# Attention with a feed-forward layer: the loop over the three middle head groups written out

**Trace summary.** One profiled execution on the slowest core, in us unless ns is written; L12 is line 12 of the kernel. 1 busy time (PEld: TensorE's weight loads), 2 busy tenths in 40 slices (PEclk: granted clock), 3 DMA queues, 4 the chain that ended last, 5 costly groups with the idle time before them and its releaser, 6 DMA issues.

```text
span 1517.4 us, 28460 instructions
## 1 busy us (share of the span) xinstructions
PE 1446.4 (95%) x8516; PEld 1212.3 (80%) x8516; DVE 1099.7 (72%) x2740; ACT 976.5 (64%) x2350; POOL 502.3 (33%) x624
## 2 busy tenths in 40 slices
PE   5999999999899999999899999999999999998998
PEld 5788878878688888878788888878788888877886
DVE  6787777776677777776677777776787777777555
ACT  5576667666576667766566766766566666665443
POOL 3543333322543332322443332322543332420000
PEclk9999999999999999999999999999999999999999
DMA  4000000000000000000000000000000000001000
GB/s 115 15 2 1 1 2 1 1 1 23 16 2 1 1 2 1 1 1 22 17 2 1 1 2 1 1 1 1 21 1 1 1 1 1 1 1 39 6 23 28
DMA packets 13598, 13.64 MB, mean 9 GB/s; under 512 B 2432, under 2 KB 12160, under 8 KB 13440
## 3 DMA queue, kind: packets, MB, share of 16 engines
q1 hardware_dynamic: 11536, 11.60, 2.5%
q10 hardware_dynamic: 1904, 0.14, 0.1%
HBM read 9.64 MB, written 2.10 MB: 8 GB/s over the span
## 4 chain that ended last, share of the span: by engine, by line
PE 86%; DVE 6%; ACT 4%; issue 2%; POOL 1%; DMA 0%; ACTq 0%; DVEq 0%; POOLq 0%; SPq 0%
PE slot L885 38%; PE outT L885 23%; PE tslot L958 15%; PE tslot L885 8%; DVE outT_lo L803 2%; ACT outT_hi L637 1%; PE slot L887 1%; ACT probs_odd L624 1%; ACT pT_hi L632 1%; DVE block_max L774 1%; PE tslot L937 1%; DVE bn L728 1%; DVE pT_lo L798 0%; DMA x<-in_L_attn_x_dram 0%; DVE probs_even L735 0%
## 5 line engine op out<-in xcount | busy, mean ns | idle before, releaser
L798 DVE TENSOR_TENSOR pT_lo<-tslot,pT_hi 128x512 fp32r<-128x512 f32 x544 | 374.4, 689 | 195.6 <-ACT pT_hi L632 192.5
L632 ACT ACTIVATE pT_hi<-tslot 128x512 fp32r<-128x512 f32 x544 | 326.2, 600 | 214.0 <-PE tslot L958 213.7
L774 DVE TENSOR_REDUCE block_max<-slot 128x1 f32<-128x512 f32 (+3 forms) x640 | 365.0, 603 | 56.1 <-PE slot L885 52.8
L540 POOL TENSOR_SCALAR probs_odd<-probs_odd,row_inv 128x256 f32<-128x256 f32 (+8 forms) x156 | 164.3, 1058 | 378.7 <-DVE row_inv L701 378.6
L540 POOL TENSOR_SCALAR probs_even<-probs_even,row_inv 128x384 f32<-128x384 f32 (+11 forms) x152 | 149.8, 989 | 337.4 <-DVE row_inv L701 337.3
L885 PE MATMUL slot<-kT_hi,qT_lo 128*128 128x512 f32 (+2 forms) x640 | 255.7, 400 | 0.0
L885 PE MATMUL outT<-pT_hi,v_hi 128*128 128x512 f32 x544 | 250.5, 460 | 2.1 <-DVE pT_lo L798 2.1
L885 PE MATMUL slot<-kT_hi,qT_hi 128*128 128x512 f32 (+2 forms) x640 | 241.0, 377 | 9.5 <-ACT probs_even L624 4.8
L624 ACT ACTIVATE probs_odd<-slot,bias,q_scale 128x512 f32<-128x512 f32 (+1 forms) x320 | 236.8, 742 | 15.1 <-DVE scaled_max L787 14.6
L624 ACT ACTIVATE probs_even<-slot,bias,q_scale 128x512 f32<-128x512 f32 (+2 forms) x320 | 222.1, 699 | 26.1 <-DVE scaled_max L787 25.0
L885 PE MATMUL slot<-kT_lo,qT_hi 128*128 128x512 f32 (+2 forms) x640 | 234.7, 367 | 0.0
(11 more groups left out here) (117 smaller groups left out, 2498.7 us busy)
## 6 DMA issues: line engine op xcount, KB each, us to landing
x<-in_L_attn_x_dram SPq DMA_DIRECT2D x4, 512.0 KB, 7.1
w_raw<-in_L_attn_Wq_dram SPq DMA_DIRECT2D x4, 512.0 KB, 4.0
w_raw<-in_L_attn_Wo_dram SPq DMA_DIRECT2D x4, 512.0 KB, 3.8
out_dram<-x SPq DMA_DIRECT2D x16, 128.0 KB, 1.7
w_raw<-in_L_ffn_down_w_dram SPq DMA_DIRECT2D x1, 704.0 KB, 4.1
probs_even<-in_L_ffn_gate_w_dram SPq DMA_DIRECT2D x1, 640.0 KB, 4.4
probs_even<-in_L_ffn_up_w_dram SPq DMA_DIRECT2D x1, 640.0 KB, 5.6
w_raw<-in_L_attn_Wk_dram SPq DMA_DIRECT2D x4, 128.0 KB, 2.2
```

The costliest lines, as they stand in the source:

```text
L540: nc.gpsimd.tensor_scalar(row, row, row_inv[:, i % 2, h:h + 1], 1.0, ALU.mult, ALU.mult).then_inc(probs_ready, 1)
L632: nc.scalar.activation(pT_hi[:, n % PBUFS, :], bank[:, :], ACT.Copy).then_inc(t_hi, 1)
L774: nc.vector.tensor_reduce(block_max[:, a, h, b:b + 1], bank[:, 0:blocks[b][1]], AX.X, ALU.max).then_inc(max_done, 1)
L798: nc.vector.tensor_tensor(pT_lo[:, n % PBUFS, :], bank[:, :], pT_hi[:, n % PBUFS, :].bitcast(fp32), ALU.subtract).then_inc(t_free, 1)
```

**Timings so far.**

| | before |
|---|---|
| time, median of 3 runs | 1519.03 us (1518.82 to 1520.26) |
| span of the profiled execution | 1517.4 us |
| instructions executed | 28460 |
| TensorE matmul busy | 1446.4 us (95%) |
| VectorE busy | 1099.7 us (72%) |
| ScalarE busy | 976.5 us (64%) |
| GpSimd busy | 502.3 us (33%) |
| instruction transfers, two queues | 1.21 MB and 0.69 MB |

**Reference program.**

```python
def reference(x, Wq, Wk, Wv, Wo, gq, gk, gate_w, up_w, down_w, gate_s, up_s, down_s):
    n = layernorm(x)
    q = rms_norm((n @ Wq).reshape(1, 2048, 16, 128), gq)
    k = rms_norm((n @ Wk).reshape(1, 2048, 4, 128), gk)
    v = (n @ Wv).reshape(1, 2048, 4, 128)
    k, v = jnp.repeat(k, 4, axis=2), jnp.repeat(v, 4, axis=2)
    attn = jnp.einsum('bqhd,bkhd->bhqk', q, k) * 128 ** -0.5
    attn = softmax(jnp.where(causal, attn, -jnp.inf))
    x = x + jnp.einsum('bhqk,bkhd->bqhd', attn, v).reshape(1, 2048, 2048) @ Wo
    n = layernorm(x)[0]
    h = silu((n @ gate_w.T) * gate_s) * ((n @ up_w.T) * up_s)
    return x + (h @ down_w.T) * down_s
```

**Modification.** On each of the five engines the hardware loop over the middle groups becomes a Python loop: the code of the middle part is emitted three times, with `g` a number, and no register, jump or computed wait value is left in it. The steps, their order and the tiles stay, and so do the loops of the feed-forward part. On the queue that issues the weight loads, their offsets become constants as well.

```diff
             load_kvq(0)
             load_o(0)
-            with sp.Fori(0, GROUPS - 1) as g:
+            for g in range(GROUPS - 1):
 
                 sp.wait_ge(w_split, 3 * g + 3)
                 load_kvq(g + 1)
...
             run(first, -1)
-            with pool.Fori(0, GROUPS - 1) as g:
+            for g in range(GROUPS - 1):
                 run(middle, g)
             run(final, GROUPS - 1)
...
-            with act.Fori(0, GROUPS - 1) as g:
+            for g in range(GROUPS - 1):
                 run(middle, g)
...
-            with dve.Fori(0, GROUPS - 1) as g:
+            for g in range(GROUPS - 1):
                 run(middle, g)
...
             pe.wait_ge(consts, 4)
             run(first, -1)
-            with pe.Fori(0, GROUPS - 1) as g:
+            for g in range(GROUPS - 1):
                 run(middle, g)
             run(final, GROUPS - 1)
```

**After the run.** Run time went down by 0.51%.

The changed kernel takes 1511.82 us (median of 4 runs, 1509.58 to 1512.98) against 1518.93 us before (4 runs, 1518.82 to 1520.26): 7.1 us less, ratio 0.9949 with a 95% interval of 0.9935 to 0.9963. The profiled execution has a span of 1511.2 us.

A forecast was written before the change was run, and what follows sets the result against it. The prediction took TensorE to bound the kernel throughout, its matmuls busy 95% of the span. Two loop edges of 3.00 us each gave 1519.03 - 6.0 = 1513.0 us, with a range of 1510.5 to 1516.5 us.

The forecast's parts named there:

- TensorE's own jump back at the two edges of its loop: Two idle TensorE stretches before a projection matmul, at most 2.1 us each, 4.2 us in all, were taken as the backward jumps.
- The sum, 6.0 us for two edges: Output projection to 384-key scores: 16.41 us at a loop edge less 13.41 at the exit, 3.00 us saved per edge.
- the rest of the two groups: Inside the loop body, constant waits should bring nearly nothing more, as TensorE is the limit there.
- a stop costs more than its own length: Behind each jump, 3.00 us lost against 2.08 idle, as matmuls ran at a lower clock, partly swallowed by a ScalarE wait.
- constant waits bring nearly nothing by themselves: In the body, nearly no gain: TensorE matmuls have the same mean durations in looped groups and the last one.
- the longer program fetches no more: Instruction transfers should not grow, since the looped body seemed to be fetched anew on every pass already.
- the feared stops: TensorE's queue runs dry in the longer program: ten stops of 2.1 us, near 1534 us; slower by over 0.2%: chance 0.07.
- 67 bytes per instruction: Whole kernel before: 1.90 MB of transfers for 28460 executed instructions, suggesting the looped body is fetched on every pass.

**Why the prediction was right.**

**The main cause is TensorE's own jump back at the two edges of its loop.** TensorE bounds the kernel, and at each edge it stood still for 2.08 us that ended with nothing but its own next instruction (the profile's "issue"). With the loop put back on TensorE alone, all other engines written out, the stops came back (2.47 and 2.35 us) and the kernel took 1517.9 us, the time before within 0.1%; with TensorE alone written out and the loops kept on the other four engines it took 1512.52 us, against 1511.82 us for the whole change and 1518.57 to 1518.93 us for the kernel before.

**The sum, 6.0 us for two edges, was right and a little small: 7.1 us was measured.** It came from a comparison inside the old trace: from the last output-projection matmul of a group to the scores over 384 keys TensorE took 16.41 us at the second loop edge and 13.41 us at the exit into the last group, whose code is straight. Two steps of it were mis-sized. The exit was not free of the loop: written out on all engines the same steps take 13.13 us, and with the loops kept on all engines but TensorE they still take 13.42 us at that place (1070.72 - 1057.30), but 13.14 us with the loop on TensorE alone, so some 0.28 us of the old exit came from the loops of the other engines. The edges therefore gave 3.17 and 3.28 us, 6.45 us in all. The other 0.73 us come from the rest of the two groups, 0.36 us each, which the forecast had put at nearly nothing; straight code with computed waits has 0.50 and 0.63 us more there than with constants, which points to the waits.

**That a stop costs more than its own length was right.** Of the 3.2 us of an edge 2.08 are the stop. The matmuls behind it ran at a lower granted clock: in 3 us behind the old second edge it was 0.51 of full speed, and 11 matmuls began there; at the same steps after the change it is 1.00, and 18 begin, which are the two levels of 1.2 and 2.4 GHz. Part is given back: the wait for ScalarE's exponentials that follows is 1.33 us now and was 1.22 and 1.10 us.

**That constant waits bring nearly nothing by themselves was right.** Straight code in which every wait of the middle groups compares with a computed value executes 3581 instructions more and took 1511.7 us, no more than the changed kernel. Its middle groups are 0.28 and 0.42 us longer in the trace, which three groups would make about 1 us by estimate, less than the runs scatter. So the constants in the waits are a side effect; nearly all of the time came from the jumps that went with them.

**That the longer program fetches no more was right, and the feared stops did not come.** The instruction transfers fell from 1.90 to 1.52 MB. Straight code with computed waits, which executes about as many instructions as the kernel before (28398 against 28460), moved 1.76 MB (1.15 and 0.61), so the loop did fetch its body anew on every pass, as the forecast supposed from its 67 bytes per instruction. No new stop of TensorE that ends with issue is in the list of waits; the way to a slower kernel that the forecast named, TensorE's queue running dry for ten stops of 2.1 us, did not happen. One stop of 1.52 us that ends with issue, which the forecast does not mention, stands in the last group of both kernels, at 1376.30 us before and 1367.79 us after; no transfer of TensorE's instructions begins between 1357 and 1386 us in the kernel before, so it is of another kind.

**The stop goes with a fetch of the loop's code.** At each of the four stops seen, two in the kernel before and two with the loop on TensorE alone, one transfer of TensorE's instructions begins just before the last matmul of the pass and takes 1.0 to 1.4 us, the longer stops with the longer transfers, and the next matmul starts 1.5 to 1.7 us after its end. Loop control alone costs nothing that the trace shows: with each copy in a loop of one pass, which has the jumps but never goes back, the kernel took 1511.16 us. A jump back over a short body costs nothing either: in the feed-forward loop, with 309 instructions of TensorE in a pass (144 of them matmuls), no instructions are fetched in the 60 us around its two jumps back, and the trace shows no idle time of TensorE. A pass of the middle loop has 4380 instructions on TensorE, of them 1960 matmuls and as many weight loads; both lengths are counted in the trace of the kernel before. The Trainium skill, in "Runtime: NRT & Kernel Launch", section "Instruction fetch mechanics", says that a taken branch to code outside "the current 2-page window" of instructions has to wait until that code is fetched, and that TensorE's instruction memory holds 2048 instructions. The traces agree: 4380 instructions back is a fetch and a stop of 2.08 us, 309 back is neither. Where the limit lies between the two lengths was not tried.

**What to carry to other kernels.**

Where the engine that sets the time runs a hardware loop, look at its idle time at the loop edge that ends with issue; price the edge by the same steps where they run in straight code, from one marker well before to one well behind, since the clock and the next wait change the figure. The engine's own instruction queue tells whether the jump fetches: look for a transfer that begins at the edge. Here writing out that engine alone brought nearly all of the gain (1512.52 us against 1511.82 us), and the loops of the other engines could stay. The loop with a short body, that of the feed-forward part, showed neither a fetch nor a stop that writing it out could save.

**What was not expected of the hardware.**

Some 3600 more instructions for computed waits cost 0.28 and 0.42 us in two groups of 338 us by the trace, by estimate about 1 us in three, and nothing that the medians show. And the length of a stop follows the fetch in it: 2.08 us where the transfer took 0.99 and 1.06 us, 2.47 and 2.35 us where it took 1.38 and about 1.3 us.
